# The shared expert's second product, moved out of the last route in part

## The diff under test

The second product of batches 0 to 4 stays in the route. That of batch 5 is issued by TensorE behind the last tile of the expert stage, into bank 7. Those of batches 6 and 7 are issued by TensorE in the join, into banks 1 and 2. VectorE adds the three late products in the join, ahead of the planes of batches 0, 2 and 4. Since the hidden layer of the late batches must live until then, the three planes are loaded to three separate places in SBUF in place of one.

```diff
+def shared_y(pe, m, b, bank):
+    shT, sw2, b2, cwT, y_full, _ = m["shared_y"]
+    for q in range(QT):
+        y = bank[:, q * D:(q + 1) * D]
+        for k in range(KD):
+            pe.matmul(y, shT[:, b, k, q * P:(q + 1) * P], sw2[:, k, :], start=(k == 0), stop=False)
+        ins = pe.matmul(y, cwT[:, QT * b + q, :], b2, start=False, stop=True)
+    ins.then_inc(y_full, 1)
...
-                for b in range(B):
+                for b in range(EARLY_Y):
                     pe.wait_ge(cwT_ready, b // 2 + 1)
                     if b >= 2:
                         pe.wait_ge(y_added, b - 1)
...
+                    shared_y(pe, m, b, ps[2 + b % 2])
...
-                for b in range(B):
+                for b in range(EARLY_Y):
                     dve.wait_ge(y_full, b + 1)
                     dve.tensor_tensor(tile2(x, b), tile2(x, b), ps[2 + b % 2][:, :], ALU.add).then_inc(y_added, 1)
...
                     pe_step(pe, j, j % U, j >= 2, e[j + 2], e[j], tiles - j)
+                shared_y(pe, m, EARLY_Y, ps[7])
                 return
...
+EARLY_Y = 5
...
-    got = Carve(m["w2"], m["W1WORDS"]).take(P, TOP1, NT, D)
+    y_full, y_added = m["shared_y"][4:]
+    after = Carve(m["w2"], m["W1WORDS"])
+    after.at = m["shared_y_at"]
+    got = (ffn1_buffers(m)["x3T"].rearrange("p k (t d) -> p (k t) d", d=D), after.take(P, NT, D),
+           Carve(m["r"], m["RW"]).take(P, NT, D))
+
+    def late_bank(b):
+        return m["psum"][7 if b == EARLY_Y else b - EARLY_Y]
...
+        @block.tensor
+        def _(pe):
+            for b in range(EARLY_Y + 1, B):
+                shared_y(pe, m, b, late_bank(b))
+
         @block.vector
         def _(dve):
             for b in range(B):
+                late = EARLY_Y + b // 2
+                if b % 2 == 0 and late < B:
+                    dve.wait_ge(y_full, late + 1)
+                    dve.tensor_tensor(tile2(x, late), tile2(x, late), late_bank(late)[:, :], ALU.add).then_inc(y_added, 1)
+                if b >= EARLY_Y:
+                    dve.wait_ge(y_added, b + 1)
                 dve.wait_ge(row_in[b][0], row_in[b][1] + 16 * TOP1)
                 for k in range(TOP1):
                     if k:
                         dve.wait_ge(joined, TOP1 * b + k)
-                    dve.tensor_tensor(tile2(x, b), tile2(x, b), got[:, k, b * QT:(b + 1) * QT, :]
+                    dve.tensor_tensor(tile2(x, b), tile2(x, b), got[k][:, b * QT:(b + 1) * QT, :]
                                       .rearrange("p t d -> p (t d)"), ALU.add).then_inc(joined, 1)
```

More of the change, by code:

```diff
@@ L1280, in route @@
         assert cs.at <= m["shared_at"]
+        m["shared_y_at"] = cs.at
         cw_full, cwT_ready, y_full, y_added, b2_in = (m["sem"]("s1_" + t) for t in (
@@ L1283, in route @@
         ps, x = m["psum"], m["x"]
+        m["shared_y"] = shT, sw2, b2, cwT, y_full, y_added
     with nc.Block(no_gpsimd_drain=True) as block:
@@ L1998, in join1 @@
 def join1(nc, a, m, out):
-    got = Carve(m["w2"], m["W1WORDS"]).take(P, TOP1, NT, D)
+    y_full, y_added = m["shared_y"][4:]
[3 more added lines that the diff above has]
+           Carve(m["r"], m["RW"]).take(P, NT, D))
+    assert after.at <= m["shared_at"] + EARLY_Y * KD * S
+    def late_bank(b):
+        return m["psum"][7 if b == EARLY_Y else b - EARLY_Y]
     sem = m["sem"]
@@ L2010, in rows @@
         ts = slice(b * QT, (b + 1) * QT)
-        eng.dma_start(got[:, k, ts, :], planes[k, :, ts, :]).then_inc(row_in[b][0], 16)
+        eng.dma_start(got[k][:, ts, :], planes[k, :, ts, :]).then_inc(row_in[b][0], 16)
     with nc.Block(no_gpsimd_drain=True) as block:
```

## The computation

```python
shared = jax.nn.relu(xt @ sW1 + sb1) @ sW2 + sb2
probs = jax.nn.softmax(xt @ router_W + router_b, axis=-1)
top_p, top_i = jax.lax.top_k(probs, 3)
cw = jnp.zeros((n, 15)).at[jnp.arange(n)[:, None], top_i].set(top_p)
h = jax.nn.relu(jnp.einsum('nd,edh->neh', xt, eW1) + eb1)
ye = jnp.einsum('neh,ehd->ned', h, eW2) + eb2
routed = jnp.einsum('ned,ne->nd', ye, cw)
x = x + shared + routed
```

## The kernel as it stood

| | before |
|---|---|
| median of three runs | 1090.53 us |
| profiled execution, its own time | 1088.57 us |
| its span in the profile | 1086.8 us |
| granted TensorE clock, mean | 0.926 |
| TensorE / VectorE / ScalarE / GpSimd busy | 937.3 / 569.0 / 447.7 / 345.2 us |
| second product in the route, first to last matmul's start | 883.1 to 909.5 us |
| expert stage, first SyncE issue to last scatter's issue | 911.2 to 1059.1 us |
| join, first SyncE issue to the end | 1061.9 to 1086.8 us |

### One profiled run, no edit

The page is one execution under the profiler, slowest core; times in us unless marked ns, Lnnn a source line. Parts: engine busy times, 40 slices in busy tenths (PEclk is TensorE's granted clock), DMA queues, the critical chain, the costliest instruction groups (busy, mean ns, idle before and its releaser), DMA issues. The chain is left out here.

```text
span 1086.8 us, 23445 instructions
## 1 busy us (share of the span) xinstructions
PE 937.3 (86%) x7994; PEld 795.1 (73%) x7995; DVE 569.0 (52%) x1668; ACT 447.7 (41%) x1008; POOL 345.2 (32%) x368
## 2 busy tenths in 40 slices
PE   7999999977898878888847999997999897999990
PEld 5677777766787767778736999996788764888870
DVE  2565566655778875887740000001378551555555
ACT  2554455432777766777712111111344320333320
POOL 3022111001345553455750111111116670444440
PEclk9999999989998998899857999998899898999995
DMA  7098999204333441344118655513335221344428
GB/s 233 9 309 290 408 425 425 127 1 107 108 114 103 138 129 59 103 137 124 60 44 308 205 180 194 184 63 116 112 112 177 82 111 45 120 127 131 125 96 314
DMA packets 80099, 169.93 MB, mean 156 GB/s; under 512 B 10385, under 2 KB 55714, under 8 KB 73858
## 3 DMA queue, kind: packets, MB, share of 16 engines
q1 hardware_dynamic: 63040, 90.51, 26.7%
q0 software_dynamic: 13632, 73.37, 17.5%
q10 hardware_dynamic: 3330, 4.76, 1.3%
HBM read 83.72 MB, written 84.89 MB: 155 GB/s over the span
## 5 line engine op out<-in xcount | busy, mean ns | idle before, releaser
L1567 POOL DMA_INDIRECT ys<-r_all,to x85 | 81.5, 959 | 263.6 <-DVE r_all L1530 159.2
L1489 PE MATMUL bank<-w_all,r_all 128*128 x616 | 146.9, 380 | 0.0
L914 ACT ACTIVATE r_all<-bank,r_all 128x256 f32<-128x256 f32 x256 | 108.9, 483 | 62.8 <-DVE r_all L965 61.6
L1489 PEld LDWEIGHTS bank<-w_all,r_all 128*128 128x128 f32 x616 | 110.6, 190 | 12.0 <-issue 0.4
L1530 DVE COPY r_all<-bank 128x256 f32<-128x256 f32 x23 | 9.8, 425 | 160.7 <-PE bank L1489 160.7
L805 PE MATMUL bank<-ident,r_all 128*128 128x128 f32 x512 | 89.4, 303 | 4.0 <-issue 4.0
L965 DVE TENSOR_REDUCE r_all<-bank 128x2 f32<-128x512 f32 x128 | 86.2, 681 | 10.1 <-PE bank L795 9.7
L971 POOL TENSOR_TENSOR r_all<-r_all 128x512 f16<-128x512 f32 x64 | 75.5, 1181 | 40.2 <-ACT r_all L921 40.1
L1455 PE MATMUL bank<-r_all,w_all 128*128 128x128 f32 x736 | 88.2, 279 | 0.0
L1455 PEld LDWEIGHTS bank<-r_all,w_all 128*128 128x128 f32 x736 | 86.4, 196 | 0.1
L921 ACT COPY r_all<-bank 128x512 f32<-128x512 f32 x128 | 76.1, 594 | 21.7 <-PE bank L805 21.1
(11 more groups left out here) (198 smaller groups left out, 1779.5 us busy)
## 6 DMA issues: line engine op xcount, KB each, us to landing
zs<-z_all POOLq DMA_DIRECT2D x15, 2304.0 KB, 21.5
w_all<-in_w SPq DMA_DIRECT2D x31, 1024.0 KB, 5.0
zs<-z_all POOLq DMA_DIRECT2D x8, 2112.0 KB, 17.3
r_all<-zs SPq DMA_DIRECT2D x62, 144.0 KB, 2.2
w_all<-in_ew SPq DMA_DIRECT2D x12, 640.0 KB, 4.8
w_all<-k_parts SPq DMA_DIRECT2D x16, 384.0 KB, 4.7
q_parts<-w_all SPq DMA_DIRECT2D x24, 128.0 KB, 2.4
k_parts<-w_all SPq DMA_DIRECT2D x8, 384.0 KB, 2.6
```

The source lines that it names most:

```text
L914: ins = act.activation(p[:, h % 2, q, :], s_ps[h % 2][:, q * S:(q + 1) * S], ACT.Exp, bias=nmax[:, h % 2, q:q + 1])
L1489: ins = pe.matmul(y_ps[p][:, 0:D], hT[:, p, i, :], w2[:, bass.ds(e * (MK * D) + i * D, D)], start=(i == 0), stop=(i == MK - 1))
L1567: pool.indirect_dma_start(ys, bass.IndirectOffsetOnAxis(m["to"][:, j:j + 1], 0), y[:, u, :], None).then_inc(y_out[u], 16)
```

## Timing with the edit

The edit saved 0.97% of the run time.

| | before | after |
|---|---|---|
| median of all runs | 1090.05 us (6 runs, 1088.67 to 1092.36) | 1080.43 us (6 runs, 1078.92 to 1085.19) |
| profiled execution, its own time | 1088.57 us | 1080.61 us |
| its span in the profile | 1086.8 us | 1078.8 us |
| granted TensorE clock, mean | 0.926 | 0.926 |

The ratio is 0.9903, with a 95% interval of 0.9883 to 0.9923. The change gives 9.6 us, by its interval between 8.4 and 12.8 us.

A forecast was written before the change was run, and what follows sets the result against it. The prediction took TensorE to bound the kernel at the last route's end. It summed -10.1 + 0.2 + 1.1 = -8.8 us, from 1090.5 to 1081.7 us, with a range of 1079.2 to 1085.2 us.

The forecast's parts named there:

- The route gives 10.1 us: End of the last route: with five batches left at 3.37 us each, the expert stage starts 10.1 us earlier.
- The product behind the last tile costs 0.2 us, a tie: Expert stage's end: batch 5's product ends near 1061.5 us, the join began at 1061.88 us; 0.2 us put on it.
- The join costs 1.1 us: Join: two more sums on VectorE's gapless chain add 1.4 us, less the 0.27 us it waited: 1.1 us.
- The loads keep their number and sizes: Join: the loads stay the same in number and size; no term for them in the sum.
- The late products of batches 6 and 7 are ready in time, even at half clock: Join: 6.7 us of TensorE, 13.5 us at half clock, ending by 1075.4 us, about when the sum wants the last.
- The expert stage may lose its clock and 12 us: Expert stage, 147 us: clock falling 8% gives 12 us back, end 1093.9 us; slower by over 0.3% had chance 0.02.

## Afterwards

### Why the prediction was right, but for one size

The main cause is TensorE's time at the end of the last route. There the engines meet before the expert stage may begin, the scatters had landed by 898 us, and TensorE ran on to 910 us, with VectorE adding each batch behind it. Three of its eight batches were taken away, at 3.37 us each. In the profiles the way from the first product to the expert stage's first issue fell from 28.00 to 17.89 us, by 10.11 us. With all eight products put back, and only the planes' three places kept from the change, it was 28.00 us again, and the time 1090.95 us against 1091.25 us before.

Step by step:

- **The route gives 10.1 us.** Right: 10.11 us measured. It held since five batches still end behind the scatters. With none in the route it became only 4.5 us shorter still, and ended 2.81 us behind the start of its last scatter. The Trainium skill, page "DMA: Bandwidth & Descriptors", section "Anatomy of one DMA — SWDGE (gpsimd) path", puts a fixed cost of some 2.0 us on such a transfer, most of it the receipt of the write; the trace agrees in kind, as 2.81 to 2.84 us here hold issue, transfer, landing and the blocks' meeting together.
- **The product behind the last tile costs 0.2 us, a tie.** It costs nothing: the join began 2.83 us behind the last scatter's start before and 2.84 us after, and 2.83 us again with the late products left out. With two batches there it was 5.97 us, which puts TensorE's margin with one at 0.23 us.
- **The join costs 1.1 us.** This is the term that was mis-sized: in the two profiles the join grew from 24.92 to 25.40 us, by 0.48 us. It was priced as two sums of 0.69 us less a wait of 0.27 us, and the planes' new places were put at nothing ("The loads keep their number and sizes"). Measured from the join's first load to the end of its last sum, the late work costs 1.07 us (22.91 us with it, 21.84 us with the late products and their sums left out). That this is so near 1.1 us is in part luck, as two errors cancel: a late sum works on another batch of `x` than its neighbours and takes 0.60 to 0.61 us of the chain and not the mean of 0.69 us, and the wait that the two fill was smaller than 0.27 us, 0.10 us where the late work was left out. The step that failed is the one about the loads. With the planes in three places and all products back in the route the last sum ended 21.81 us behind the first load, and so about 0.4 us sooner than in two profiles of the kernel before, 22.27 and 22.21 us. The last 0.16 us of the difference lie behind the last sum, in a stretch that differs between executions of the same kernel by 0.55 us.
- **The late products of batches 6 and 7 are ready in time, even at half clock.** Ready, but the half clock did not come: TensorE's full rate held through the join's start (the granted clock was 1.00), and the products were done by 1060.2 us, the first late sum in the chain at 1062.72 us.
- **The expert stage may lose its clock and 12 us.** It did not: 147.81 us before, 147.65 us after, and 147.7 to 148.0 us in all other kernels. The end that was forecast for that case, 1093.9 us, is 0.2 us off its own terms, as 1081.7 and 12 us make 1093.7 us.

Sum: -10.11 + 0.01 + 0.48 us in the join and -0.16 us in the expert stage, with 0.05 us ahead of the first product, is -9.73 us from the route's first issue to the end. The medians differ by 9.62 us. The prediction had -8.8 us to 1081.7 us; the measured median is 1080.43 us.

### What to carry to other kernels

Where all engines meet at a block's end, price each one's own end against the others': what is taken from the last one gives its full time back until the next one's end, here 10.1 us and 4.5 us more, after which the scatters were the last. Work may be moved for nothing into a wait for a scatter's landing, if it fits; here one batch of 3.33 us fitted with 0.23 us to spare, and a second cost 3.1 us. When a kernel's executions differ by microseconds ahead of the place that was changed, compare landmarks and not spans.

### What the runs showed of the hardware

**VectorE pays for a wait on its own last result.** Sums of the same size start 0.72 us apart where the second waits for the first, whose rows of `x` it also reads, and 0.60 to 0.61 us apart where it does neither. The Trainium skill, page "VectorE: DVE Perf Modes", section "The DRAIN you can't avoid", has eight copies take the same time with a semaphore after each as with one after the last, and says too that an operation which is not held back starts earlier. The trace agrees with the second: a sum that waits for nothing starts before the one ahead of it, of 0.69 us, is over. The first does not hold here: waiting on the sum just issued, together with reading its rows, costs 0.11 to 0.12 us, and the measurement decides.

**TensorE kept its full clock through a short gap.** The clock that was granted from 1053.4 us on was 1.00, the level of 2.4 GHz, though TensorE had been idle for 0.67 us between the product behind the last tile and those of the join. The stretches of the kernel after:

```profile
1053.40:1056.00 2.60, 2.56 (x10) 1.65 (x10) 0.69 (x1) 0.00 (x0) 0.00 (x0) 1.00 0.46 143
1056.00:1060.00 4.00, 4.00 (x16) 2.23 (x14) 1.36 (x2) 0.00 (x0) 0.00 (x0) 1.00 1.01 349
```

**The clock falls at the same work, but not at the same time or for as long.** Ahead of the route stands work that the change does not touch. The stretches of the kernel before:

```profile
859.00:863.00 4.00, 4.00 (x17) 3.39 (x17) 3.38 (x18) 0.84 (x2) 2.23 (x3) 0.84 0.30 115
863.00:867.00 4.00, 2.79 (x29) 2.13 (x28) 0.92 (x3) 1.91 (x4) 2.57 (x5) 1.00 0.10 37
867.00:871.00 4.00, 4.00 (x13) 3.17 (x12) 0.77 (x4) 0.84 (x2) 3.09 (x4) 0.57 0.30 113
```

and those of the kernel after:

```profile
859.00:863.00 4.00, 3.54 (x17) 2.78 (x15) 3.56 (x18) 1.26 (x4) 2.10 (x4) 1.00 0.31 115
863.00:867.00 4.00, 1.74 (x20) 1.51 (x20) 1.16 (x4) 1.49 (x4) 2.57 (x5) 0.79 0.00 0
867.00:871.00 4.00, 4.00 (x13) 3.46 (x13) 0.95 (x5) 0.00 (x0) 3.08 (x4) 0.50 0.32 121
```

After, TensorE is busy for 1.74 of 4 us, and then the granted clock is 0.50, the level of 1.2 GHz, through four busy microseconds. Before, it had been busy for 2.79 of the 4 us ahead and met the same stretch at 0.57, and there was another dip, to 0.84 at 859 us, where the other execution has 1.00. The Trainium skill, page "TensorE: Matmul & The Clock Gate", section "Part 1: The HAM clock gate", says that the cold stretch differs from run to run with the gate's phase. The trace agrees that it differs; as TensorE's own waits ahead of it differed too, it does not show that the phase is the reason. In the seven profiles of this study the route began anywhere from 873.19 to 879.03 us, the two of the kernel before at both ends of that. That these dips make up all of it was not shown.
